# A fused attention kernel over image rows: two instructions reordered, one on GpSimd and one on VectorE

## Chip, core and metric

The kernel runs on one core of a Trainium2 chip. The metric is the device time of one execution in microseconds (us); lower is better. The engines are called PE (TensorE, the matrix engine; PEld is its weight load), DVE (VectorE), ACT (ScalarE), POOL (GpSimd) and SP (SyncE, which here issues all DMAs).

## What is computed

The input x has 64 images of 128 rows, 128 columns and 64 channels, in float32. Each image row (128 positions x 64 channels) is normalised and attends to itself:

```
xn = (x - moving_mean) * rsqrt(moving_var + 0.001) * gamma + beta
q, k, v = xn @ Wq + bq, xn @ Wk + bk, xn @ Wv + bv
attn = softmax(q @ k^T / 8)          # 128 x 128 for each image row
out = xn + (attn @ v) @ Wo + bo
```

## The kernel before

The weights are folded once at the start: the scores of a row come from g = (folded q-k matrix) x^T and x^T itself, and the output from u = probs x x followed by one folded matrix w_o. After that the kernel goes over 1024 groups of 8 image rows (GROUP = 8), with everything in float32.

Each of the five engines runs its own instruction stream, a function `step(r, t)` called for t = -3, -2, ..., and the streams meet only through semaphores. A step works on several groups at once, as a software pipeline. The order inside `step` is written by hand and is the order on that engine. `uses(r, n)` is the value that a semaphore must have reached for group n. Tiles have 2, 4 or 8 buffers, so a producer also waits until the reader of 2, 4 or 8 groups ago is done.

For group n the work is:

- SP loads x twice: as x_quads (four DMAs, blocks for the transposition) and as x_in. Its step is: quads of group t+4, x_in of group t+4, then the store of y of group t-3, for which it waits for y_found.
- DVE makes xT from x_quads (L440). PE multiplies it to g_ps (L521), and ACT copies it to g (L316). PE makes the scores of the 8 rows in score_ps (L494, 16 matmul passes).
- POOL makes x_weighted (L254), one product with two rows of weights: its first 64 channels are the normalised x, the other ones, with one constant column, are summed by DVE to a constant for each score row (L432, const_found). POOL adds out_bias to the first part: x_scaled_rows (L270).
- DVE takes the maximum of each score row (L407, max_found), adds the constant (L423, top_found), and turns it to the negative bias neg_top (L426, neg_top_found).
- ACT makes the exponentials with neg_top as bias and sums them (L294, 8 activations a group). PE transposes the probs in two halves (L481), ACT copies each half to probsT (L308, L323). PE multiplies to u_ps (L505), DVE copies it to uT (L416, u_kept), and PE multiplies uT by w_o: one of four parts at L529, the other three at L540, to o_ps.
- DVE multiplies by the reciprocal of the sums (L446) to attn (L401), POOL adds x_scaled_rows to y (L263, y_found), and SP stores it.

The order of PE in step t is: scores of t, u of t-2, first half of the transposes of t-1, g of t+1, first part of o of t-2, second half of the transposes of t-1, the other parts of o of t-2. The order of DVE is: L401 of t-3, L407 of t, L416 of t-2, L423 and L426 of t, L432 of t+1, L440 of t+2, L446 of t-2. The order of POOL is: L254 of t+2, L263 of t-3, L270 of t+2. L254 waits for x_loaded, for const_found of two groups before and for x_scaled of two groups before.

Of the kernel before, what the change touches and what calls it, by code (L numbers as in the profile page):

```python
# [6 lines left out]
ALU = mybir.AluOpType  # L7
# [10 lines left out]
def build(nc: bass.Bass, x, gamma, beta, mean, var, wq, bq, wk, bk, wv, bv, wo, bo, out):  # L18
    B, H, W, C = x.shape
    PAIRS = GROUP // 2  # L20
# [10 lines left out]
    with ExitStack() as ctx:  # L31
        def sb(name, shape, dtype=F32):
            return ctx.enter_context(nc.sbuf_tensor(name, shape, dtype))

        def psum(name, shape=(128, 512)):
            return ctx.enter_context(nc.psum_tensor(name, list(shape), F32))
# [4 lines left out]
        def sem_ring(name, size=SEMS):  # L41
            return [sem(f"{name}{i}") for i in range(size)]
# [6 lines left out]
        x_weighted = sb("x_weighted", [128, 2, GROUP, 2 * C + 1])  # L49
        x_scaled_rows = sb("x_scaled_rows", [128, 8, GROUP, C])  # L50
# [5 lines left out]
        uT = sb("uT", [128, 2, PAIRS, W])  # L56
# [32 lines left out]
        u_ps, g_ps, probsT_ps, o_ps = (psum(n) for n in ("u_ps", "g_ps", "probsT_ps", "o_ps"))  # L89
# [9 lines left out]
        u_made = sem_ring("u_made")  # L99
        o_made = sem_ring("o_made")  # L100
        xT_kept = sem_ring("xT_kept")
        g_kept = sem_ring("g_kept")
        u_kept = sem_ring("u_kept")
# [10 lines left out]
        x_weighed = sem_ring("x_weighed")  # L114
        x_scaled = sem_ring("x_scaled")
        y_found = sem_ring("y_found")
# [21 lines left out]
        def uses(r, n):  # L138
            k = n // SEMS + 1
            return 2 * r + k if isinstance(r, int) else r.uses[k]  # L140
# [9 lines left out]
        def load_uses(r, n):  # L150
            k = n // 8 + 1
            return DMA_INC * (r + k) if isinstance(r, int) else r.dma8[k]

        def group(r, n):
            return (r if isinstance(r, int) else r.r) * BODY + n

        def parts(n):
            return n % SEMS
# [13 lines left out]
        def exists(r, n, peeled):  # L172
            return not peeled or 0 <= group(r, n) < N
# [59 lines left out]
        @block.gpsimd  # L233
        def _(pool):
            nc.gpsimd.memset(ident[:], 0.0).then_inc(pool_const, 1)
            nc.gpsimd.memset(w_g[:], 0.0).then_inc(pool_const, 1)
            nc.gpsimd.memset(w_o[:], 0.0).then_inc(pool_const, 1)
            pool.wait_ge(pool_const, POOL_CONSTS)
            nc.gpsimd.affine_select(out=ident[:], in_=ident[:], compare_op=ALU.not_equal, fill=1.0, base=0,
                                    pattern=[[-1, 128]], channel_multiplier=1).then_inc(pool_const, 1)  # L240

            weights_b = row_weights[:, None, :, :].broadcast_to([128, GROUP, 2, C])
            bias_b = out_bias[:, None, :].broadcast_to([128, GROUP, C])
            pool.wait_ge(dve_setup, DVE_READY)

            def step(r, t, peeled):
                n = t + 2
                if exists(r, n, peeled):
                    s = parts(n)
                    pool.wait_ge(x_loaded[n % 8], load_uses(r, n))  # L250
                    if exists(r, n - 2, peeled):
                        pool.wait_ge(const_found[parts(n - 2)], uses(r, n - 2))
                        pool.wait_ge(x_scaled[parts(n - 2)], uses(r, n - 2))
                    nc.gpsimd.tensor_tensor(x_weighted[:, n % 2, :, 0:2 * C].rearrange("p s (h c) -> p s h c", h=2), x_in[:, n % 8, :, None, :].broadcast_to([128, GROUP, 2, C]),  # L254
                                            weights_b, ALU.mult).then_inc(x_weighed[s], 1)
                n = t - 3
                if exists(r, n, peeled):
                    s = parts(n)
                    pool.wait_ge(attn_kept[s], uses(r, n))
                    pool.wait_ge(x_scaled[s], uses(r, n))  # L260
                    if exists(r, n - 4, peeled):
                        pool.wait_ge(y_stored[s], dma_uses(r, n - 4))
                    nc.gpsimd.tensor_tensor(y[:, s], attn[:, s], x_scaled_rows[:, n % 8], ALU.add).then_inc(y_found[s], 1)  # L263
                n = t + 2
                if exists(r, n, peeled):
                    s = parts(n)
                    pool.wait_ge(x_weighed[s], uses(r, n))
                    if exists(r, n - 8, peeled):
                        pool.wait_ge(y_found[s], uses(r, n - 8))
                    nc.gpsimd.tensor_tensor(x_scaled_rows[:, n % 8], x_weighted[:, n % 2, :, 0:C], bias_b,  # L270
                                            ALU.add).then_inc(x_scaled[s], 1)

            pipeline(pool, step, dma=True)

# [55 lines left out]
        def _(dve):  # L330
# [50 lines left out]
            for h in range(2):  # L381
                p = slice(h * C, (h + 1) * C)
# [10 lines left out]
            def step(r, t, peeled):  # L393
                n = t - 3
                if exists(r, n, peeled):
                    s = parts(n)
                    dve.wait_ge(sum_inverted[s], uses(r, n))
                    dve.wait_ge(o_made[s], uses(r, n))
                    if exists(r, n - 4, peeled):
                        dve.wait_ge(y_found[s], uses(r, n - 4))  # L400
                    nc.vector.tensor_tensor(attn[:, s], o_rows, inv_sum[:, s, :, None].broadcast_to([128, GROUP, C]),  # L401
                                            ALU.mult).then_inc(attn_kept[s], 1)
                n = t
                if exists(r, n, peeled):
                    s = parts(n)
                    dve.wait_ge(scores_made[s], uses(r, n))
                    nc.vector.tensor_reduce(row_stat[:, s, :, ROW_MAX].rearrange("p (h k) -> p h k", h=2),  # L407
                                            score_ps[n % 2][:].rearrange("p h (k w) -> p h k w", k=PAIRS),
                                            AX_X, ALU.max).then_inc(max_found[s], 1)
                n = t - 2  # L410
                if exists(r, n, peeled):
                    s = parts(n)
                    dve.wait_ge(u_made[s], uses(r, n))
                    if exists(r, n - 2, peeled):
                        dve.wait_ge(o_made[parts(n - 2)], uses(r, n - 2))
                    nc.vector.tensor_copy(uT[:, n % 2], u_ps[:].rearrange("p (k w) -> p k w", k=PAIRS)) \  # L416
                        .then_inc(u_kept[s], 1)
                n = t
                if exists(r, n, peeled):
                    s = parts(n)  # L420
                    dve.wait_ge(max_found[s], uses(r, n))
                    dve.wait_ge(const_found[s], uses(r, n))
                    nc.vector.tensor_reduce(row_stat[:, s, :, NEG_SUM], row_stat[:, s, :, ROW_MAX:NEG_SUM], AX_X, ALU.add,  # L423
                                            negate=True).then_inc(top_found[s], 1)
                    dve.wait_ge(top_found[s], uses(r, n))
                    nc.vector.tensor_reduce(neg_top[:, s, :], row_stat[:, s, :, ROW_CONST:NEG_SUM + 1], AX_X,  # L426
                                            ALU.add).then_inc(neg_top_found[s], 1)
                n = t + 1
                if exists(r, n, peeled):
                    s = parts(n)  # L430
                    dve.wait_ge(x_weighed[s], uses(r, n))
                    nc.vector.tensor_reduce(row_stat[:, s, :, ROW_CONST], x_weighted[:, n % 2, :, C:2 * C + 1],  # L432
                                            AX_X, ALU.add).then_inc(const_found[s], 1)
                n = t + 2
                if exists(r, n, peeled):
                    s = parts(n)
                    dve.wait_ge(quads_loaded[s], quad_uses(r, n))
                    if exists(r, n - 4, peeled):
                        dve.wait_ge(scores_made[s], uses(r, n - 4))
                    nc.vector.transpose(xT[:, s].rearrange("p k w -> p (k w)"),  # L440
                                        x_quads[:, s].rearrange("p k w -> p (k w)")).then_inc(xT_kept[s], 1)
                n = t - 2
                if exists(r, n, peeled):
                    s = parts(n)
                    dve.wait_ge(probs_b_found[s], uses(r, n))
                    nc.vector.reciprocal(inv_sum[:, s, :], prob_sum[:, s, :]).then_inc(sum_inverted[s], 1)  # L446
# [118 lines left out]
```

## Time and profile before

| | |
|---|---|
| median of 3 runs | 5052.59 us (5052.57 to 5053.36) |
| the profiled execution | 5052.57 us, span 5050.8 us |
| groups | 1024 |
| PE, busy share of the span | 99% |
| POOL | 96% |
| ACT | 91% |
| DVE | 83% |
| DMA engines, mean | 82% |

The span runs from the first to the last instruction of the profiled execution. A busy share is an average over it: two engines at 99% and 96% may still leave only one that sets the pace. Which one does is read from the timeline and from the chain of work that ended last. In a timeline a row gives the start and the duration in us, the engine, the line, the tile written and the tiles read, how many instructions are merged (x1, x16), and in brackets how long the engine was idle before and what ended that. Matmuls are pipelined, and the end of a merged row of matmuls is modelled; their starts are of more use. An instruction on DVE, ACT or POOL may start a little before the one ahead of it ends.

### The profile page before, as it was taken

The numbers are of one execution on the slowest core, as the hardware profiler recorded it, in microseconds if no ns is written. First come the engines' busy times: TensorE is split into PE (matmuls) and PEld (weight loads), VectorE is DVE, ScalarE is ACT, GpSimd is POOL, SyncE is SP. The second block draws the span as 40 slices with busy tenths as digits, with TensorE's granted clock in tenths as the row PEclk, the third lists the DMA queues.
The fourth block names the chain that finished last, engine by engine and source line by source line (L and its number), as shares of the span: only waits on it lengthen the run. The fifth ranks groups of instructions, "written<-read, shape, count | busy, mean of one in ns | idle before, by whom it ended". The sixth has DMA issues, their size and how long they took to land.

```text
span 5050.8 us, 171699 instructions
## 1 busy us (share of the span) xinstructions
PE 5017.7 (99%) x51224; PEld 4097.2 (81%) x51224; DVE 4168.3 (83%) x8226; ACT 4619.3 (91%) x19460; POOL 4860.0 (96%) x3080
## 2 busy tenths in 40 slices
PE   7999999999999999999999999999999999999999
PEld 6888888888888888888888888888888888888887
DVE  6888888888888888888888888888888888888887
ACT  7999999999999999999999999999999999999998
POOL 7999999999999999999999999999999999999998
PEclk9999999999999999999999999999999999999999
DMA  7888888888888888888888888888888888888886
GB/s 136 161 161 161 161 161 161 161 161 161 160 161 160 161 161 161 161 161 161 161 161 160 162 160 161 161 160 161 160 161 161 161 161 161 161 161 161 161 161 136
DMA packets 4294235, 806.26 MB, mean 160 GB/s; under 512 B 4294208, under 2 KB 4294208, under 8 KB 4294208
## 3 DMA queue, kind: packets, MB, share of 16 engines
q1 hardware_dynamic: 4294208, 805.93, 82.2%
q8 instruction: 13, 0.21, 0.0%
q14 instruction: 14, 0.11, 0.0%
HBM read 537.10 MB, written 268.44 MB: 159 GB/s over the span
## 4 chain that ended last, share of the span: by engine, by line
PE 99%; issue 0%; DVE 0%; SPq 0%; POOL 0%; ACT 0%; DMA 0%; POOLq 0%; DVEq 0%; ACTq 0%
PE score_ps L494 22%; PE u_ps L505 21%; PE probsT_ps L481 21%; PE g_ps L521 17%; PE o_ps L540 14%; PE o_ps L529 4%; POOL y L263 0%; DMA bias_col<-in_L_conv_bv 0%; ACT probs L294 0%; PE u_ps L470 0%; SPq L180 0%; SPq L178 0%; SPq L182 0%; ACT g L316 0%; POOL x_weighted L254 0%
## 5 line engine op out<-in xcount | busy, mean ns | idle before, releaser
L294 ACT ACTIVATE probs<-score_ps,neg_top 128x128 f32<-128x128 f32 x8192 | 2935.6, 393 | 2.5 <-DVE neg_top L426 2.5
L254 POOL TENSOR_TENSOR x_weighted<-x_in,row_weights 128x1024 f32<-128x1024 f32 x1024 | 2424.9, 2368 | 173.0 <-POOL x_scaled_rows L270 66.8
L294 ACT ACTIVATION_READ_ACCUMULATOR probs<-score_ps,neg_top 128x1 f32 x8192 | 1894.7, 231 | 0.0
L407 DVE TENSOR_REDUCE row_stat<-score_ps 128x8 f32<-128x1024 f32 x1024 | 1255.4, 1226 | 353.2 <-PE score_ps L494 353.2
L263 POOL TENSOR_TENSOR y<-attn,x_scaled_rows 128x512 f32<-128x512 f32 x1024 | 1307.6, 1277 | 13.6 <-DVE attn L401 13.6
L481 PE MATMUL probsT_ps<-ident,probs 128*128 128x128 f32 x8192 | 1286.5, 280 | 0.7 <-ACT probsT L308 0.7
L270 POOL TENSOR_TENSOR x_scaled_rows<-x_weighted,out_bias 128x512 f32<-128x512 f32 x1024 | 1224.2, 1196 | 0.4
L494 PE MATMUL score_ps<-xT,g 64*128 64x128 f32 x16384 | 1190.8, 285 | 2.0 <-ACT g L316 2.0
L505 PE MATMUL u_ps<-probsT,x_in 128*64 128x128 f32 x16384 | 1120.5, 279 | 0.0
L494 PEld LDWEIGHTS score_ps<-xT,g 64*128 64x128 f32 x16384 | 994.6, 187 | 128.4 <-ACT g L316 5.3
L401 DVE TENSOR_TENSOR attn<-o_ps,inv_sum 128x512 f32<-128x512 f32 x1024 | 707.9, 691 | 467.1 <-DVE inv_sum L446 391.9
L481 PEld LDWEIGHTS probsT_ps<-ident,probs 128*128 128x128 f32 x8192 | 911.2, 141 | 177.2 <-issue 175.7
L521 PE MATMUL g_ps<-xT,w_g 128*128 128x512 f32 x2048 | 1050.3, 595 | 2.9 <-DVE xT L440 2.9
L505 PEld LDWEIGHTS u_ps<-probsT,x_in 128*64 128x64 f32 x16384 | 873.3, 136 | 124.2 <-ACT probsT L323 0.4
L308 ACT ACTIVATE probsT<-probsT_ps 128x512 f32<-128x512 f32 x1024 | 614.9, 600 | 391.1 <-PE probsT_ps L481 391.1
L540 PE MATMUL o_ps<-w_o,uT 128*128 128x128 f32 x6144 | 853.3, 275 | 0.0
L529 PEld LDWEIGHTS o_ps<-w_o,uT 128*128 128x128 f32 x2048 | 384.9, 188 | 494.0 <-DVE uT L416 287.5
L540 PEld LDWEIGHTS o_ps<-w_o,uT 128*128 128x128 f32 x6144 | 766.6, 192 | 0.0
L440 DVE STREAM_TRANSPOSE xT<-x_quads 128x512 f32<-128x512 f32 x1024 | 718.5, 702 | 0.0
L316 ACT ACTIVATE g<-g_ps,g_bias 128x512 f32<-128x512 f32 x1024 | 696.8, 680 | 15.9 <-PE g_ps L521 15.9
L432 DVE TENSOR_REDUCE row_stat<-x_weighted 128x8 f32<-128x520 f32 x1024 | 702.2, 686 | 1.7 <-POOL x_weighted L254 1.7
L416 DVE COPY uT<-u_ps 128x512 f32<-128x512 f32 x1024 | 696.4, 680 | 0.7 <-PE u_ps L505 0.7
(66 smaller groups left out, 1843.2 us busy)
## 6 DMA issues: line engine op xcount, KB each, us to landing
x_quads<-in_x SPq DMA_DIRECT2D x4096, 64.0 KB, 2.2
x_in<-in_x SPq DMA_DIRECT2D x1024, 256.0 KB, 2.9
out<-y SPq DMA_DIRECT2D x1024, 256.0 KB, 2.7
norm_row<-in_L_conv_gamma SPq DMA_DIRECT2D x1, 32.0 KB, 3.7
norm_row<-in_L_conv_beta SPq DMA_DIRECT2D x1, 32.0 KB, 3.7
norm_row<-in_L_conv_moving_mean SPq DMA_DIRECT2D x1, 32.0 KB, 4.2
norm_row<-in_L_conv_moving_var SPq DMA_DIRECT2D x1, 32.0 KB, 4.4
norm_row<-in_L_conv_bo SPq DMA_DIRECT2D x1, 32.0 KB, 4.7
```

The lines of the kernel that those rows point to most:

```text
L254: nc.gpsimd.tensor_tensor(x_weighted[:, n % 2, :, 0:2 * C].rearrange("p s (h c) -> p s h c", h=2), x_in[:, n % 8, :, None, :].broadcast_to ...
L263: nc.gpsimd.tensor_tensor(y[:, s], attn[:, s], x_scaled_rows[:, n % 8], ALU.add).then_inc(y_found[s], 1)
L270: nc.gpsimd.tensor_tensor(x_scaled_rows[:, n % 8], x_weighted[:, n % 2, :, 0:C], bias_b, ALU.add).then_inc(x_scaled[s], 1)
L294: last = nc.scalar.activation(probs[:, n % 2, q, :], score_ps[n % 2][:, q // PAIRS, q % PAIRS * W:(q % PAIRS + 1) * W], ACT.Exp, bias=neg_ ...
L401: nc.vector.tensor_tensor(attn[:, s], o_rows, inv_sum[:, s, :, None].broadcast_to([128, GROUP, C]), ALU.mult).then_inc(attn_kept[s], 1)
L407: nc.vector.tensor_reduce(row_stat[:, s, :, ROW_MAX].rearrange("p (h k) -> p h k", h=2), score_ps[n % 2][:].rearrange("p h (k w) -> p h k ...
L440: nc.vector.transpose(xT[:, s].rearrange("p k w -> p (k w)"), x_quads[:, s].rearrange("p k w -> p (k w)")).then_inc(xT_kept[s], 1)
L481: last = nc.tensor.transpose(probsT_ps[:, (q - first) * W:(q - first + 1) * W], probs[:, n % 2, q, :], ident[:])
L494: last = nc.tensor.matmul(score_ps[n % 2][:, h, k * W:(k + 1) * W], g[half, s, k, :], xT[half, s, k, :], start=True, stop=True)
L505: last = nc.tensor.matmul(u_ps[h * C:(h + 1) * C, k * W:(k + 1) * W], x_in[:, n % 8, PAIRS * h + k, :], probsT[:, n % 2, PAIRS * h + k, :] ...
L521: nc.tensor.matmul(g_ps[:], w_g_all, xT[:, s].rearrange("p k w -> p (k w)"), start=True, stop=True).then_inc(g_made[s], 1)
L540: last = nc.tensor.matmul(o_pairs[:, :, k, :], uT[:, n % 2, k, :], w_o_all, start=True, stop=True)
```

## The change

On POOL, the addition that makes x_scaled_rows of group t+2 (L270) moves ahead of the addition that makes y of group t-3 (L263); it now comes directly behind the product x_weighted of the same group (L254), which it reads. On DVE, the copy of u_ps to uT of group t-2 (L416) moves behind the two small reductions that make neg_top of group t (L423, L426). Operands, waits and semaphores of the moved instructions stay the same.

```diff
@@ POOL, step(r, t)
                     nc.gpsimd.tensor_tensor(x_weighted[:, n % 2, :, 0:2 * C].rearrange("p s (h c) -> p s h c", h=2), x_in[:, n % 8, :, None, :].broadcast_to([128, GROUP, 2, C]),
                                             weights_b, ALU.mult).then_inc(x_weighed[s], 1)
+                    pool.wait_ge(x_weighed[s], uses(r, n))
+                    if exists(r, n - 8, peeled):
+                        pool.wait_ge(y_found[s], uses(r, n - 8))
+                    nc.gpsimd.tensor_tensor(x_scaled_rows[:, n % 8], x_weighted[:, n % 2, :, 0:C], bias_b,
+                                            ALU.add).then_inc(x_scaled[s], 1)
                 n = t - 3
...
                     nc.gpsimd.tensor_tensor(y[:, s], attn[:, s], x_scaled_rows[:, n % 8], ALU.add).then_inc(y_found[s], 1)
-                n = t + 2
-                if exists(r, n, peeled):
-                    s = parts(n)
-                    pool.wait_ge(x_weighed[s], uses(r, n))
-                    if exists(r, n - 8, peeled):
-                        pool.wait_ge(y_found[s], uses(r, n - 8))
-                    nc.gpsimd.tensor_tensor(x_scaled_rows[:, n % 8], x_weighted[:, n % 2, :, 0:C], bias_b,
-                                            ALU.add).then_inc(x_scaled[s], 1)
@@ DVE, step(r, t), behind L407
-                n = t - 2
-                if exists(r, n, peeled):
-                    s = parts(n)
-                    dve.wait_ge(u_made[s], uses(r, n))
-                    if exists(r, n - 2, peeled):
-                        dve.wait_ge(o_made[parts(n - 2)], uses(r, n - 2))
-                    nc.vector.tensor_copy(uT[:, n % 2], u_ps[:].rearrange("p (k w) -> p k w", k=PAIRS)) \
-                        .then_inc(u_kept[s], 1)
                 n = t
...
                     nc.vector.tensor_reduce(neg_top[:, s, :], row_stat[:, s, :, ROW_CONST:NEG_SUM + 1], AX_X,
                                             ALU.add).then_inc(neg_top_found[s], 1)
+                n = t - 2
+                if exists(r, n, peeled):
+                    s = parts(n)
+                    dve.wait_ge(u_made[s], uses(r, n))
+                    if exists(r, n - 2, peeled):
+                        dve.wait_ge(o_made[parts(n - 2)], uses(r, n - 2))
+                    nc.vector.tensor_copy(uT[:, n % 2], u_ps[:].rearrange("p (k w) -> p k w", k=PAIRS)) \
+                        .then_inc(u_kept[s], 1)
                 n = t + 1
```

## Rows read from the trace of the kernel before

**Rows 1.** The page: busy time by engine, and the chain that ended last.

```profile
PE 5017.7 (99%) x51224; PEld 4097.2 (81%) x51224; DVE 4168.3 (83%) x8226; ACT 4619.3 (91%) x19460; POOL 4860.0 (96%) x3080
...
PE 99%; issue 0%; DVE 0%; SPq 0%; POOL 0%; ACT 0%; DMA 0%; POOLq 0%; DVEq 0%; ACTq 0%
```

**Rows 2.** Busy us by engine in 2000:3000: PE, PEld, DVE, ACT, POOL; then clock, DMA.

```profile
2000.00:3000.00 1000.00, 1000.00 (x10228) 817.28 (x10226) 830.35 (x1636) 921.88 (x3887) 970.20 (x614) 1.00 0.83 161
```

**Rows 3.** The timeline of one step in the middle, with the uT before it.

```profile
2502.44 0.68 DVE L416 COPY uT<-u_ps 128x512 f32<-128x512 f32 x1
...
2506.07 1.09 PE L505 MATMUL u_ps<-probsT,x_in 128*64 128x128 f32 x16
...
2506.19 1.23 DVE L407 TENSOR_REDUCE row_stat<-score_ps 128x8 f32<-128x1024 f32 x1 [0.35 <-PE score_ps L494]
...
2507.33 0.68 DVE L416 COPY uT<-u_ps 128x512 f32<-128x512 f32 x1
...
2507.79 0.60 ACT L308 ACTIVATE probsT<-probsT_ps 128x512 f32<-128x512 f32 x1 [0.38 <-PE probsT_ps L481]
...
2507.93 0.16 DVE L423 TENSOR_REDUCE row_stat<-row_stat 128x8 f32<-128x16 f32 x1
2508.06 0.19 PEld L529 LDWEIGHTS o_ps<-w_o,uT 128*128 128x128 f32 x1 [0.28 <-DVE uT L416]
2508.12 0.17 DVE L426 TENSOR_REDUCE neg_top<-row_stat 128x8 f32<-128x16 f32 x1
2508.21 0.69 DVE L432 TENSOR_REDUCE row_stat<-x_weighted 128x8 f32<-128x520 f32 x1
2508.32 0.37 ACT L294 ACTIVATE probs<-score_ps,neg_top 128x128 f32<-128x128 f32 x1
2508.45 0.39 PE L529 MATMUL o_ps<-w_o,uT 128*128 128x128 f32 x2
```

**Rows 4.** The timeline of the first step, DVE: no uT between L407 and L423.

```profile
33.14 1.23 DVE L407 TENSOR_REDUCE row_stat<-score_ps 128x8 f32<-128x1024 f32 x1 [2.13 <-PE score_ps L494]
...
34.40 0.17 DVE L423 TENSOR_REDUCE row_stat<-row_stat 128x8 f32<-128x16 f32 x1
...
34.60 0.17 DVE L426 TENSOR_REDUCE neg_top<-row_stat 128x8 f32<-128x16 f32 x1
34.69 0.68 DVE L432 TENSOR_REDUCE row_stat<-x_weighted 128x8 f32<-128x520 f32 x1
```

**Rows 5.** The timeline of the tail, where PE waits for uT.

```profile
5044.42 0.30 PEld L529 LDWEIGHTS o_ps<-w_o,uT 128*128 128x128 f32 x2 [1.03 <-DVE uT L416]
...
5044.64 0.75 PEld L540 LDWEIGHTS o_ps<-w_o,uT 128*128 128x128 f32 x6
5044.75 0.83 PE L540 MATMUL o_ps<-w_o,uT 128*128 128x128 f32 x6
```

**Rows 6.** The timeline of POOL in the first steps: the first has no y.

```profile
41.61 2.38 POOL L254 TENSOR_TENSOR x_weighted<-x_in,row_weights 128x1024 f32<-128x1024 f32 x1
...
44.07 1.18 POOL L270 TENSOR_TENSOR x_scaled_rows<-x_weighted,out_bias 128x512 f32<-128x512 f32 x1
...
45.21 2.37 POOL L254 TENSOR_TENSOR x_weighted<-x_in,row_weights 128x1024 f32<-128x1024 f32 x1
...
47.54 1.28 POOL L263 TENSOR_TENSOR y<-attn,x_scaled_rows 128x512 f32<-128x512 f32 x1
...
48.77 1.19 POOL L270 TENSOR_TENSOR x_scaled_rows<-x_weighted,out_bias 128x512 f32<-128x512 f32 x1
...
49.92 2.36 POOL L254 TENSOR_TENSOR x_weighted<-x_in,row_weights 128x1024 f32<-128x1024 f32 x1
```

**Rows 7.** The timeline of POOL in the middle step.

```profile
2507.68 1.21 POOL L270 TENSOR_TENSOR x_scaled_rows<-x_weighted,out_bias 128x512 f32<-128x512 f32 x1
...
2509.03 2.37 POOL L254 TENSOR_TENSOR x_weighted<-x_in,row_weights 128x1024 f32<-128x1024 f32 x1
```

**Rows 8.** The timeline and the page: an issue of x_in, and its time to landing.

```profile
2505.95 0.39 SPq L192 DMA_DIRECT2D x_in<-in_x  x1
...
x_in<-in_x SPq DMA_DIRECT2D x1024, 256.0 KB, 2.9
```

## The prediction

> **What bounds the kernel now.** I read the page first: it says which engine's work ends last. TensorE is busy 99% of the span, and the chain that ended last is TensorE for 99% of it [rows 1]. A busy share alone doesn't prove a bound, so the second view is the table of stretches. In 2000 to 3000 us TensorE is busy 1000.00 us of 1000.00, DVE 830.35, ACT 921.88, POOL 970.20, at a granted clock of 1.00 (the higher of the two levels, 2.4 GHz) [rows 2]. Two things follow. Nothing that only makes another engine earlier can shorten the steady part. And whatever makes TensorE wait once per group of 8 rows is paid some 1000 times: one step is 4.89 us long (uT starts at 2502.44 and again at 2507.33) [rows 3].
>
> The third view is the timeline of one step; the question is how late each input of TensorE may come. The order on TensorE is scores, u, first half of the probs transposes, g, the first fourth of o, second half of the transposes, the rest of o. The moved uT copy feeds the "first fourth of o" (L529). In [rows 3] uT ends at 2507.33+0.68 = 2508.01, the weight load of o starts 0.05 us later at 2508.06, and its matmul only at 2508.45, when the g matmuls have streamed through. A weight load runs ahead of its matmul, so I need its lead: in the tail of the kernel uT really does come last. There the weight load starts at 5044.42, the third one (L540) at 5044.64, and the third matmul at 5044.75. In the steady step the first matmul of o starts at 2508.45 and weight load and matmul run in pairs 0.11 apart, as 5044.64 and 5044.75 do [rows 5]. So an uncovered load puts 0.11 us between its start and its matmul. The load could therefore start at 2508.45-0.11 = 2508.34 without cost. **The slack of uT is 0.28 us.** (The 0.28 in the bracket of that load's row is something else, idle time of the load path ahead of it, and costs nothing now.)
>
> **DVE: uT moves behind the two small reductions.** Nothing is added or removed; each instruction still runs once a step. But the order changes what each wait hides. Before: max (L407), uT (L416), then L423 and L426. L423 needs the result of L407; L426 that of L423. L416 covered the first of these handoffs. Start to start in [rows 3]: L407 to L416 is 1.14 us, although L407 takes 1.23: an independent instruction starts some 0.09 before the end of the one ahead. L423 to L426 is 0.19 to 0.20 with a duration of 0.16 (0.17): a dependent one starts 0.03 after the end.
>
> The new order L407, L423, L426 without uT between is already in the trace: the first steps have no uT yet. There L407 to L423 is 34.40-33.14 = 1.26, L423 to L426 0.20, and L426 to the next independent instruction (L432) 0.09 [rows 4]. So uT will start 1.26+0.195+0.09 = 1.545 us after L407, instead of 1.14: **0.405 us later**. Two waits stand ahead of uT and one ahead of L432; both of uT's have been met by then (u's matmuls are through by 2506.07+1.09 = 2507.16, and o of two groups ago is a step old), so I give them nothing. Bounds of this term: 0.35 if small instructions overlap as long ones do in part; 0.49 if uT does not start before the end of L426 (0.17 instead of 0.09).
>
> **What is late next: TensorE.** 0.405 of lateness against 0.28 of slack. Worked as a loop, from the first u matmul (the moment that the scores have streamed): L407 starts 2506.19-2506.07 = 0.12 later; +1.545 to uT; +0.73 to the weight load of o (2507.33 to 2508.06); +0.11 to its matmul: 2.505. TensorE itself needs 2508.45-2506.07 = 2.38 for u, transposes and g [rows 3]. **Stall: 2.505-2.38 = 0.125 us a step.** It is not given back: behind the waiting load on TensorE stand the second half of the transposes, the rest of o and the next scores, and L407 of the next step waits for these scores. So the loop closes, every step is 0.125 longer, and the period becomes 5.015. Both moved instructions meet in 1022 of the 1024 groups: 1022 x 0.125 = 128 us.
>
> Bounds of the stall: below, if the load were to hide altogether, uT at +0.405 would leave 2.395-2.38 = 0.015; above, if the full duration of a load (0.19, L529) stood ahead of the matmul instead of 0.11, 0.205; with uT not overlapping L426, 0.21. I take 0.11, since the tail row has exactly this situation.
>
> The Trainium skill (VectorE: DVE Perf Modes, section The DRAIN you can't avoid) speaks against my price: eight chained copies took the same 13.88 us with a semaphore behind each as with one at the end, so a semaphore "costs nothing extra". Here the trace disagrees: 1.26 with the dependence against 1.14 without it for the same L407 [rows 3, 4], 0.12 us for one handoff. What the rule would make of the time is the first rival.
>
> **The other edges of the DVE move.** neg_top is ready 0.47 earlier (1.26+0.195+0.17 = 1.63 after L407 instead of 2508.12+0.17-2506.19 = 2.10). The first exponential starts at 2508.32, just behind it, but also behind the ACT copy L308 that ends at 2508.39 [rows 3]; so ACT gains at most some hundredths, and ACT is not the bound [rows 2]: worth nothing. L432 and all behind it start 0.6 us after uT: 1.545+0.60 = 2.145 after L407 instead of 2508.21-2506.19 = 2.02, 0.125 later, the same as the stall. DVE is idle for 17% of the time, 0.8 us a step [rows 2], so it stays covered.
>
> **POOL: x_scaled_rows (L270) moves ahead of y (L263).** Removed: y no longer stands between L254 and L270, so L270 waits bare for L254. The first steps, with no y yet, show the pair back to back: L254 at 41.61, L270 at 44.07, L254 at 45.21, so 2.46 and 1.14; y takes 48.77-47.54 = 1.23 start to start [rows 6]. POOL's own cycle becomes 2.46+1.14+1.23 = 4.83, where before it is 2.33+1.23+1.14 = 4.70. Both are under the step of 4.89, and further under 5.015. In the steady part POOL isn't free-running anyway: L270 ends at 2507.68+1.21 = 2508.89, L432 on DVE at 2508.21+0.69 = 2508.90, and L254 starts at 2509.03 [rows 3, 7]. The code makes L254 wait for const_found, so I read this gap as a wait for L432, though the profile names L270. Cover: 0.06 us on the old step, 0.185 on the new. Price: nothing; without the cover 1022 x the excess.
>
> Queues behind it: y ends 2.46+1.14+1.28 = 4.88 after L254 instead of 2.33+1.28 = 3.61, 1.27 later. SP waits for y before each store, and the four x_quads issues and one x_in issue stand behind that store, so all loads go out 1.27 later as well. The issue of x_in at 2505.95 lands 2.9 us later, at 2508.85 [rows 8]. It is for the L254 one step after that of 2509.03, at 2513.92 [rows 7]: 5.1 us of slack become 3.8. x_quads is issued ahead of x_in and read by L440 more than two steps later, so it has more. attn waits for y of four groups earlier. All of it: nothing. A gain from this part is excluded too, as TensorE never waits for POOL.
>
> **The sum.** The profiled execution took 5052.57 us (span 5050.8, 1.8 around it); the median of the three runs is 5052.59, so the same number serves for both. 5052.6 + 128 + 0 = **5181 us**, 2.5% slower. Start and tail may move by half a microsecond. A measurement of this kernel can tell 0.2% (10 us) from nothing.
>
> **Rivals.**
> 1. *Handoffs on DVE cost nothing* (the rule above). Then L407 to uT is 1.14, 0.07 for L423 (0.16 less 0.09) and 0.09, together 1.30, uT comes 0.16 later against 0.28 of slack, and TensorE never waits: 5052.6, the other side. It decides wherever uT's lateness stays under 0.28. Against it: both rows of handoffs. 0.05.
> 2. *The weight load hides under the g matmuls even when late*: stall 0.015, so 5068. For it: in the steady step load and matmul overlap freely. Against it: the tail row. 0.06.
> 3. *The uncovered part is larger*: the full 0.19 of a load, or uT starting only when L426 has ended: stall 0.205 to 0.21, 5262 to 5267. For it: no row has uT behind a short reduction. 0.06.
> 4. *POOL becomes the bound.* Its cycle is 4.74 plus the gap between L254's end and L270's start, 0.08 to 0.09 in the first steps. It decides only from a gap of 0.275 on. With 0.4 it would give 5.14 a step, 5052.6+1022 x 0.25 = 5308. Against it: five starting steps, of which rows 6 show one, all with under 0.1. 0.03.
> 5. *The forecast*, a stall of 0.08 to 0.188: 0.80.
>
> **How the numbers follow.** The predicted time is the forecast's, 5181. Its range is 5052.6+1022 x 0.08 = 5134 to 5052.6+1022 x 0.188 = 5245, and it leaves out the four rivals, 0.20 together. Rival 1 makes "within 0.2%", with a hundredth of it for a gain at start or tail by some effect not seen here: faster 0.01, same 0.04, slower 0.95.
>
> **What the changed profile would show.** uT starts 1.54 to 1.56 after L407, L423 1.26 after it. The weight load of L529 then starts about 2.40 after the first u matmul, and TensorE shows a new idle time ahead of L529, put down to uT, near 0.1 us each. TensorE's busy share falls to some 97 to 98%. The step is 5.0 to 5.03 us. L270 follows L254 by 2.46, y L270 by some 1.14; POOL's gap ahead of L254 stays or grows to about 0.2, and ends with L432. x_in is never waited for. The prediction is wrong if the lateness of uT is under 0.28 (no idle time on TensorE), or if idle time appears ahead of another TensorE line than L529, or if POOL has no gap left.

## The result, and the profile after

| | before | after |
|---|---|---|
| median | 5052.58 us (6 runs, 5052.53 to 5053.46) | 5187.49 us (6 runs, 5186.03 to 5188.87) |
| ratio to before | | 1.0266, 95% interval 1.0253 to 1.028 |
| span of the profiled execution | 5050.8 us | 5187.0 us |
| one step | 4.89 us | 5.02 us |

The change makes the kernel 2.7% slower. The forecast was 5181 us. The spans differ by 136.2 us, and over 1022 steps that is 0.133 us a step, where the forecast had 0.125. The line numbers of the changed kernel differ: L404 is the max reduction (before L407), L412 and L415 the small ones (L423, L426), L423 the uT copy (L416), L429 the reduction of x_weighted (L432), L526 the first part of o (L529), L259 x_scaled_rows (L270), L268 y (L263), L305 the ACT copy of the first half (L308).

The page of the changed kernel, busy time by engine and the chain that ended last, beside [rows 1]; under it one stretch of the table of stretches, beside [rows 2].

```profile
PE 5154.0 (99%) x51224; PEld 4019.4 (77%) x51224; DVE 4268.8 (82%) x8226; ACT 4587.1 (88%) x19460; POOL 4901.7 (94%) x3080
...
PE 99%; issue 0%; DVE 0%; POOL 0%; SPq 0%; DMA 0%; ACT 0%; POOLq 0%; DVEq 0%; ACTq 0%
```

```profile
2000.00:3000.00 1000.00, 1000.00 (x9957) 780.21 (x9958) 828.16 (x1593) 891.19 (x3784) 952.86 (x598) 1.00 0.81 157
```

Here a reader can go wrong. TensorE is again busy for 1000.00 of 1000 us and at 99% of the span, with the same clock of 1.00 and the same number of instructions, and yet it does 2.6% less: 9957 matmuls in these 1000 us against 10228 in [rows 2]. What fell visibly is the weight load, from 817.28 to 780.21, by 4.5% and thus by more than the work.

The timeline of the changed kernel in the middle shows where the time is, beside [rows 3].

```profile
2508.44 1.09 PE L502 MATMUL u_ps<-probsT,x_in 128*64 128x128 f32 x16
2508.56 1.23 DVE L404 TENSOR_REDUCE row_stat<-score_ps 128x8 f32<-128x1024 f32 x1 [0.35 <-PE score_ps L491]
...
2509.82 0.17 DVE L412 TENSOR_REDUCE row_stat<-row_stat 128x8 f32<-128x16 f32 x1
...
2510.02 0.17 DVE L415 TENSOR_REDUCE neg_top<-row_stat 128x8 f32<-128x16 f32 x1
...
2510.11 0.68 DVE L423 COPY uT<-u_ps 128x512 f32<-128x512 f32 x1
2510.16 0.60 ACT L305 ACTIVATE probsT<-probsT_ps 128x512 f32<-128x512 f32 x1 [0.55 <-PE probsT_ps L478]
2510.65 0.36 ACT L291 ACTIVATE probs<-score_ps,neg_top 128x128 f32<-128x128 f32 x1
2510.71 0.69 DVE L429 TENSOR_REDUCE row_stat<-x_weighted 128x8 f32<-128x520 f32 x1
2510.84 0.30 PEld L526 LDWEIGHTS o_ps<-w_o,uT 128*128 128x128 f32 x2 [0.69 <-DVE uT L423]
```

L404 to L412 is 1.26 us, L412 to L415 0.20, L415 to uT 0.09: uT starts 1.55 us after the max reduction, where it was 1.14. The weight load of o starts 2.40 us after the first u matmul. Before, it started 1.99 after it and the matmul 2.38 after it; now even the load is later than that.

The step before this one shows the matmul side; under it is the g row of the kernel before, in the step of [rows 3].

```profile
2504.93 1.02 PE L518 MATMUL g_ps<-xT,w_g 128*128 128x512 f32 x2
...
2505.82 0.30 PEld L526 LDWEIGHTS o_ps<-w_o,uT 128*128 128x128 f32 x2 [0.69 <-DVE uT L423]
2505.82 0.49 PE L526 MATMUL o_ps<-w_o,uT 128*128 128x128 f32 x2
...
2506.04 0.47 PEld L478 LDWEIGHTS probsT_ps<-ident,probs 128*128 128x128 f32 x4
2506.15 0.60 PE L478 MATMUL probsT_ps<-ident,probs 128*128 128x128 f32 x4
```

```profile
2507.59 1.02 PE L521 MATMUL g_ps<-xT,w_g 128*128 128x512 f32 x2
```

The matmul of L526 is drawn from 2505.82, the start of its load, but it can't begin there. The third matmul (the first of L478) starts at 2506.15, the spacing is 0.11, so the first one starts at 2505.93: 0.11 after its load, as in [rows 5]. The two g matmuls ahead of it are drawn too long as well: in the kernel before they are drawn for 1.02 us, but the matmul of o follows 0.86 after the first of them (2507.59 to 2508.45). So the drawing hides 0.11 us of a stall behind the early start of the o matmul and 0.16 in the length of the g matmuls, together more than the 0.133 of the changed kernel, and no idle time shows. The view of waits shows it on the load path instead (us in total, times, longest), first the kernel before, then the changed one.

```profile
PEld o_ps L529 <- DVE uT L416: 287.5, 1024, 1.0
PEld o_ps L529 <- issue: 206.5, 1021, 0.2
```

```profile
PEld o_ps L526 <- DVE uT L423: 709.6, 1024, 1.0
```

The sum grew by 709.6-287.5-206.5 = 215.6 us, which isn't the loss, since part of the load path's idle time was and is covered.

POOL in the changed kernel, beside [rows 6, 7]:

```profile
2506.51 2.36 POOL L254 TENSOR_TENSOR x_weighted<-x_in,row_weights 128x1024 f32<-128x1024 f32 x1
2508.94 1.19 POOL L259 TENSOR_TENSOR x_scaled_rows<-x_weighted,out_bias 128x512 f32<-128x512 f32 x1
2510.09 1.27 POOL L268 TENSOR_TENSOR y<-attn,x_scaled_rows 128x512 f32<-128x512 f32 x1
2511.53 2.35 POOL L254 TENSOR_TENSOR x_weighted<-x_in,row_weights 128x1024 f32<-128x1024 f32 x1 [0.16 <-issue]
```

x_weighted to x_scaled_rows is 2.43 us, and the next x_weighted starts 0.13 after the DVE reduction that frees its buffer (L429, 2510.71+0.69 = 2511.40), as before. POOL is not what sets the pace.

### The profile page after: what moved, and what is told of

Same layout as the page of the kernel before. It is cut to its first block, busy times and chain, and to the rows that moved or that the text cites. A ratio compares the mean times of both kernels' runs of the same rounds, so it can differ in the third digit from the quotient of the medians.

```text
span 5187.0 us, 171699 instructions
## 1 busy us (share of the span) xinstructions
PE 5154.0 (99%) x51224; PEld 4019.4 (77%) x51224; DVE 4268.8 (82%) x8226; ACT 4587.1 (88%) x19460; POOL 4901.7 (94%) x3080
## 4 chain that ended last, share of the span: by engine, by line
PE 99%; issue 0%; DVE 0%; POOL 0%; SPq 0%; DMA 0%; ACT 0%; POOLq 0%; DVEq 0%; ACTq 0%
PE score_ps L491 22%; PE probsT_ps L478 20%; PE u_ps L502 20%; PE g_ps L518 17%; PE o_ps L537 13%; PE o_ps L526 7%; POOL y L268 0%; DMA bias_col<-in_L_conv_bv 0%; PE u_ps L467 0%; DVE row_stat L404 0%; SPq L180 0%; POOL x_weighted L254 0%; SPq L178 0%; SPq L182 0%; ACT g L313 0%
## 5 line engine op out<-in xcount | busy, mean ns | idle before, releaser
L254 POOL TENSOR_TENSOR x_weighted<-x_in,row_weights 128x1024 f32<-128x1024 f32 x1024 | 2423.8, 2367 | 176.7 <-issue 100.7
L291 ACT ACTIVATION_READ_ACCUMULATOR probs<-score_ps,neg_top 128x1 f32 x8192 | 1852.0, 226 | 0.0
L404 DVE TENSOR_REDUCE row_stat<-score_ps 128x8 f32<-128x1024 f32 x1024 | 1255.1, 1226 | 354.2 <-PE score_ps L491 354.2
L268 POOL TENSOR_TENSOR y<-attn,x_scaled_rows 128x512 f32<-128x512 f32 x1024 | 1304.0, 1273 | 14.0 <-DVE attn L398 14.0
L259 POOL TENSOR_TENSOR x_scaled_rows<-x_weighted,out_bias 128x512 f32<-128x512 f32 x1024 | 1216.7, 1188 | 90.7 <-POOL x_weighted L254 20.2
L478 PE MATMUL probsT_ps<-ident,probs 128*128 128x128 f32 x8192 | 1287.3, 280 | 0.3 <-ACT probsT L305 0.3
L305 ACT ACTIVATE probsT<-probsT_ps 128x512 f32<-128x512 f32 x1024 | 611.8, 597 | 559.3 <-PE probsT_ps L478 559.3
L478 PEld LDWEIGHTS probsT_ps<-ident,probs 128*128 128x128 f32 x8192 | 911.1, 141 | 176.7 <-issue 176.7
L526 PEld LDWEIGHTS o_ps<-w_o,uT 128*128 128x128 f32 x2048 | 304.9, 188 | 709.6 <-DVE uT L423 709.6
L537 PEld LDWEIGHTS o_ps<-w_o,uT 128*128 128x128 f32 x6144 | 766.9, 192 | 0.0
L429 DVE TENSOR_REDUCE row_stat<-x_weighted 128x8 f32<-128x520 f32 x1024 | 702.5, 686 | 1.7 <-POOL x_weighted L254 1.7
L423 DVE COPY uT<-u_ps 128x512 f32<-128x512 f32 x1024 | 699.2, 683 | 1.0 <-PE u_ps L502 0.7
```

The source lines that it names most:

```text
L291: last = nc.scalar.activation(probs[:, n % 2, q, :], score_ps[n % 2][:, q // PAIRS, q % PAIRS * W:(q % PAIRS + 1) * W], ACT.Exp, bias=neg_ ...
L478: last = nc.tensor.transpose(probsT_ps[:, (q - first) * W:(q - first + 1) * W], probs[:, n % 2, q, :], ident[:])
L537: last = nc.tensor.matmul(o_pairs[:, :, k, :], uT[:, n % 2, k, :], w_o_all, start=True, stop=True)
```

## The experiments

Seven kernels, each with 4 to 11 runs. The first four ran beside one set of runs of the kernel before (median 5053.54 us, 27 runs), the last three beside another (5053.82, 7 runs). A new measurement is compared with its own set.

**One part at a time.** The first kernel has the hunk of DVE alone, the second that of POOL alone.

```diff
# e1_dve_only: POOL as in the kernel before; DVE as changed
# e2_pool_only: DVE as in the kernel before; POOL as changed
```

> Only uT moves behind the two small reductions; x_scaled_rows stays behind y on POOL. Theory (uT is 0.41 us late against 0.28 us of slack, and the rest of the loop waits): all of the loss is here, a step of 5.02 us, 5187 us. Rival (the exposed wait of x_scaled_rows for x_weighted on POOL, or the store that leaves 1.27 us later, carries part of the loss): between 5053 and 5187 us.

Measured: 5188.07 us, ratio 1.0268 (1.0252 to 1.0284).

> Only x_scaled_rows moves ahead of y on POOL; the order of DVE is that of the kernel before. Theory: POOL's own cycle rises from 4.70 to 4.83 us, still 0.06 under the step of 4.89 us, and the later stores and loads have over 3 us of slack: 5052.6 us within 0.2%. Rival (POOL becomes the bound when its gap between x_weighted and x_scaled_rows is over 0.15 us in the steady part): 5052.6 + 1022 us x the excess, so 5104 us at a gap of 0.2 us.

Measured: 5053.27 us, ratio 1.0 (0.9991 to 1.0009). The timeline of POOL alone changed, in the first steps that have a y and in the middle:

```profile
54.52 2.37 POOL L254 TENSOR_TENSOR x_weighted<-x_in,row_weights 128x1024 f32<-128x1024 f32 x1
...
59.35 2.37 POOL L254 TENSOR_TENSOR x_weighted<-x_in,row_weights 128x1024 f32<-128x1024 f32 x1
...
64.19 2.38 POOL L254 TENSOR_TENSOR x_weighted<-x_in,row_weights 128x1024 f32<-128x1024 f32 x1
...
69.08 2.37 POOL L254 TENSOR_TENSOR x_weighted<-x_in,row_weights 128x1024 f32<-128x1024 f32 x1
```

```profile
2499.95 2.37 POOL L254 TENSOR_TENSOR x_weighted<-x_in,row_weights 128x1024 f32<-128x1024 f32 x1
2502.40 1.19 POOL L259 TENSOR_TENSOR x_scaled_rows<-x_weighted,out_bias 128x512 f32<-128x512 f32 x1
...
2504.84 2.38 POOL L254 TENSOR_TENSOR x_weighted<-x_in,row_weights 128x1024 f32<-128x1024 f32 x1
```

The whole loss is in the DVE hunk and none of it in the POOL hunk. POOL's free cycle is 4.83 to 4.84 us in the first steps, as long as it can catch up; then it falls in with the 4.89 of TensorE. The cover is 0.05 us, and it was enough. Both POOL rivals fall: from x_weighted to x_scaled_rows it is 2.45 us in this step of the steady part, as in the first steps (over the whole trace it is under 2.47 in seven steps of eight and 2.53 in the eighth), and stores and loads that go out later cost nothing.

**How much lateness is free.** uT between the two small reductions:

```diff
                     nc.vector.tensor_reduce(row_stat[:, s, :, NEG_SUM], ...).then_inc(top_found[s], 1)
+                n = t - 2
+                ... (waits and copy of uT)
+                n = t
                     dve.wait_ge(top_found[s], uses(r, n))
                     nc.vector.tensor_reduce(neg_top[:, s, :], ...).then_inc(neg_top_found[s], 1)
-                n = t - 2
-                ... (waits and copy of uT)
```

> As the changed kernel, but uT stands between the two small reductions instead of behind both. Theory: uT starts 1.26 + 0.07 = 1.33 us after the max reduction, 0.19 us later than in the kernel before and inside the slack of 0.28 us, so TensorE does not wait: 5052.6 us. If lateness were paid from its first tenth on, without slack: 5052.6 + 1022 x 0.19 = 5247 us or, scaled to the measured loss of 135 us for 0.41 us, 5115 us.

Measured: 5053.25 us, ratio 1.0 (0.999 to 1.0009). Its timeline:

```profile
2501.22 1.09 PE L505 MATMUL u_ps<-probsT,x_in 128*64 128x128 f32 x16
2501.34 1.23 DVE L404 TENSOR_REDUCE row_stat<-score_ps 128x8 f32<-128x1024 f32 x1 [0.35 <-PE score_ps L494]
...
2502.68 0.68 DVE L420 COPY uT<-u_ps 128x512 f32<-128x512 f32 x1
...
2503.42 0.37 PEld L529 LDWEIGHTS o_ps<-w_o,uT 128*128 128x128 f32 x2 [0.49 <-DVE uT L420]
2503.60 0.39 PE L529 MATMUL o_ps<-w_o,uT 128*128 128x128 f32 x2
```

uT starts 1.34 after the max reduction, 0.20 later than before. The weight load is put down to uT with 0.49 us of waiting, more than the 0.28 of [rows 3], and still the matmul starts 2.38 after the first u matmul, exactly as in the kernel before. So idle time on the load path ahead of o says nothing by itself; what counts is whether the load starts more than 0.11 before the matmul's turn.

**Double the suspected cost.** uT behind the reduction of x_weighted as well:

```diff
                     nc.vector.tensor_reduce(neg_top[:, s, :], ...).then_inc(neg_top_found[s], 1)
-                (uT of t-2)
                 n = t + 1
                     nc.vector.tensor_reduce(row_stat[:, s, :, ROW_CONST], x_weighted..., ...).then_inc(const_found[s], 1)
+                (uT of t-2)
```

> As the changed kernel, but uT stands behind the next reduction (row_stat from x_weighted) as well, 0.60 us later still. Theory (a loop over uT, the first part of o, the scores and the max reduction, closed at every step): each further us of lateness is paid in full, stall 0.13 + 0.60 = 0.73 us a step, 5187 + 1022 x 0.60 = 5800 us. Rival (the loss of the change is a fixed cost of a wait on TensorE or is shared with slack elsewhere): well under 5800 us; 5187 us if it is a fixed cost.

Measured: 5799.2 us, ratio 1.1475 (1.1456 to 1.1495). Its timeline and its stretch:

```profile
2498.84 1.23 DVE L404 TENSOR_REDUCE row_stat<-score_ps 128x8 f32<-128x1024 f32 x1 [0.35 <-PE score_ps L491]
...
2500.99 0.68 DVE L429 COPY uT<-u_ps 128x512 f32<-128x512 f32 x1
...
2501.73 0.30 PEld L526 LDWEIGHTS o_ps<-w_o,uT 128*128 128x128 f32 x2 [1.29 <-DVE uT L429]
2501.73 0.49 PE L526 MATMUL o_ps<-w_o,uT 128*128 128x128 f32 x2 [0.47 <-DVE uT L429]
```

```profile
2000.00:3000.00 1000.00, 917.31 (x8897) 696.62 (x8895) 739.22 (x1423) 816.17 (x3382) 849.33 (x535) 1.00 0.72 140
```

With the four orders there is a line, each stall being the span less 5050.8, over 1022:

| kernel | uT after the max reduction | later than before | stall a step |
|---|---|---|---|
| before | 1.14 | 0 | 0 |
| uT between | 1.34 | 0.20 | 0.00 (span 5050.9) |
| changed | 1.55 | 0.41 | 0.133 (span 5187.0) |
| uT later | 2.15 | 1.01 | 0.731 (span 5798.3) |

The first 0.28 us of lateness are free, and behind that each hundredth is paid in full: 0.41-0.28 = 0.13, 1.01-0.28 = 0.73. This excludes a fixed price of a wait. Here TensorE shows idle time too, but 0.47 of 0.73: the drawing hides about 0.27 of the stall again, by the same 0.16 and 0.11.

**Is it the moment of the first weights, or DVE's order?** The changed order, with the copy split:

```diff
-                    nc.vector.tensor_copy(uT[:, n % 2], u_ps[:].rearrange(...)).then_inc(u_kept[s], 1)
+                    nc.vector.tensor_copy(uT[:, n % 2, 0:1], u_ps[:, 0:W].rearrange(...)).then_inc(u_first[s], 1)
+                    nc.vector.tensor_copy(uT[:, n % 2, 1:PAIRS], u_ps[:, W:PAIRS * W].rearrange(...)).then_inc(u_kept[s], 1)
...
-                    pe.wait_ge(u_kept[s], uses(r, n))      # ahead of the first part of o
+                    pe.wait_ge(u_first[s], uses(r, n))
...
+                    pe.wait_ge(u_kept[s], uses(r, n))      # ahead of the other three
```

> As the changed kernel, but the copy to uT is two instructions: the first fourth (128 columns), on which alone the first part of o waits, and the other three fourths. Theory: the first piece ends about 1.55 + 0.29 = 1.84 us after the start of the max reduction, so its weight load can start 1.89 after it against 2.15 allowed; no stall, 5052.6 us, although DVE has one instruction more. Rival (what costs is the order on DVE or its load, not the moment at which the first part of o gets its weights): 5187 us or more.

Measured: 5053.45 us, ratio 1.0 (0.9991 to 1.0009). Its timeline:

```profile
2501.99 1.23 DVE L405 TENSOR_REDUCE row_stat<-score_ps 128x8 f32<-128x1024 f32 x1 [0.35 <-PE score_ps L494]
...
2503.54 0.28 DVE L424 COPY uT<-u_ps 128x128 f32<-128x128 f32 x1
...
2503.74 0.55 DVE L426 COPY uT<-u_ps 128x384 f32<-128x384 f32 x1
2503.87 0.19 PEld L529 LDWEIGHTS o_ps<-w_o,uT 128*128 128x128 f32 x1 [0.29 <-DVE uT L424]
```

The order is the changed one (uT starts 1.55 after the max reduction), DVE has 1024 instructions more, and the whole loss is gone. What costs is only the moment at which the first part of o gets its weights.

**What is late next.** The changed order, with the first part of o behind the second half of the transposes on TensorE:

```diff
-                    nc.tensor.matmul(o_pairs[:, :, 0, :], uT[:, n % 2, 0, :], w_o_all, ...)   # with its waits
                 n = t - 1
...
                     transposed_probs(n, HALF).then_inc(probsT_b_made[s], 1)
+                    nc.tensor.matmul(o_pairs[:, :, 0, :], uT[:, n % 2, 0, :], w_o_all, ...)   # with its waits
```

> As the changed kernel, but on TensorE the first part of o stands behind the second half of the transposes of the probs. uT then has 0.44 us more. Theory: the wait for uT is gone, and the next wait shows: the transposes need ACT's copy of the first half, which ends 0.06 us before the g matmuls have streamed, plus 0.05 to the weight load and 0.11 to the matmul: a stall of 0.10 us, 5052.6 + 1022 x 0.10 = 5155 us, with the idle time of the load path ahead of the transposes and put down to ACT. Rival (ACT's copy is in time): 5052.6 us. Rival (uT is not what the changed kernel waits for): 5187 us or more.

Measured: 5167.9 us, ratio 1.0227 (1.021 to 1.0244), where 5155 was expected. The loss turned into the other wait, as expected, but 0.112 a step instead of 0.10. Its timeline:

```profile
2503.83 0.60 ACT L305 ACTIVATE probsT<-probsT_ps 128x512 f32<-128x512 f32 x1 [0.52 <-PE probsT_ps L478]
...
2504.54 0.42 PEld L478 LDWEIGHTS probsT_ps<-ident,probs 128*128 128x128 f32 x4 [0.72 <-issue]
...
2504.93 0.30 PEld L532 LDWEIGHTS o_ps<-w_o,uT 128*128 128x128 f32 x2
```

The weight load of the transposes starts at 2504.54, 0.11 after the end of ACT's copy (2503.83+0.60 = 2504.43). I had taken the 0.05 that DVE's uT shows. With that alone the stall would be 0.16. But the second term was too large: four weight loads of the transposes take 0.42 us here and 0.47 in the changed kernel, where nothing waits (2506.04), and the load of o starts 0.39 after the first of them. The first load takes 0.06 us and not 0.11, the mean over 600 steps as well. So 0.06 is taken off for the copy's early end, and 0.11 and 0.06 come on: 0.11 us. The idle time is put down to "issue" and not to ACT, so the name was not as expected either. The load of o, which waited 0.69 us in the changed kernel, no longer waits for uT. The place of the first part of o in the hand-made order thus bridges ACT's copy.

**Is the gap behind the max reduction idle time?** The changed order, with the reciprocal in the gap:

```diff
                                             AX_X, ALU.max).then_inc(max_found[s], 1)
+                (reciprocal of t-2, with its wait)
                 n = t
...
-                (reciprocal of t-2, at the end of the step)
```

> As the changed kernel, but the reciprocal of the sums (128x8, 0.16 us) moves into the place between the max reduction and the first small reduction. Theory: of the 1.26 us from the max reduction to the small one that reads it, the last 0.12 us are idle waiting for the result, so an independent short instruction there delays nothing: uT still starts 1.55 us after the max reduction, 5187 us. Rival (this is not idle time of DVE): uT 0.07 to 0.16 us later, 5260 to 5350 us.

Measured: 5197.89 us, ratio 1.0286 (1.0268 to 1.0303). Its timeline:

```profile
2503.31 1.23 DVE L404 TENSOR_REDUCE row_stat<-score_ps 128x8 f32<-128x1024 f32 x1 [0.35 <-PE score_ps L491]
...
2504.45 0.19 DVE L411 RECIPROCAL inv_sum<-prob_sum 128x8 f32<-128x8 f32 x1
...
2504.57 0.17 DVE L417 TENSOR_REDUCE row_stat<-row_stat 128x8 f32<-128x16 f32 x1
...
2504.86 0.68 DVE L428 COPY uT<-u_ps 128x512 f32<-128x512 f32 x1
```

The reciprocal starts 1.14 after the max reduction, and the small reduction still 1.26 after it; uT stays at 1.55. So the last 0.12 us are waiting, and a short instruction fits in. The rival's least price was 73 us more. The kernel is 10 us slower than the changed one all the same, and the trace shows where. One step in eight looks like this:

```profile
2644.19 1.23 DVE L404 TENSOR_REDUCE row_stat<-score_ps 128x8 f32<-128x1024 f32 x1 [0.35 <-PE score_ps L491]
...
2645.45 0.17 DVE L417 TENSOR_REDUCE row_stat<-row_stat 128x8 f32<-128x16 f32 x1
2645.66 0.17 DVE L420 TENSOR_REDUCE neg_top<-row_stat 128x8 f32<-128x16 f32 x1
2645.83 0.69 DVE L428 COPY uT<-u_ps 128x512 f32<-128x512 f32 x1
...
2649.31 1.23 DVE L404 TENSOR_REDUCE row_stat<-score_ps 128x8 f32<-128x1024 f32 x1 [0.25 <-PE score_ps L491]
```

The small reductions come as in the other steps (1.26 after the max reduction, then 0.21), but uT starts 1.64 after it, and the step takes 5.12 us instead of 5.02. That is paid in 125 of the 1024 steps, some 12 us. The loop of the kernel holds eight steps; why its last one delays uT only with this order isn't shown.

## Why the prediction was right, and where it missed

- **TensorE sets the pace, and a wait once a step is paid once a step.** Right: the table of four orders, and 5799.2 us where 5800 was expected.
- **The price of the DVE order, 0.405 us.** Right. The row of the first step [rows 4] carried over to the steady state: 1.26, 0.20 and 0.09 in the changed kernel, 0.41 in all. The bounds for uT behind a short reduction (0.35, 0.49) were not needed: its start overlaps as L432's did, by 0.08 (2510.02+0.17 = 2510.19 against 2510.11).
- **The slack of 0.28, and 0.11 from load to matmul.** Right, and the step on which most hung. The tail [rows 5] had the case. By the Trainium skill (TensorE: Matmul & The Clock Gate, section LDWEIGHTS (loading the stationary operand)) a load takes its number of columns over 1.2 in ns, an estimated 107 ns for 128; the trace agrees for o, with 0.11 between load and matmul when nothing covers it, while the transposes with o behind them show 0.06. The duration of 0.19 that a load shows is not its price; with it the kernel would have taken 5262 us.
- **The stall.** Mis-sized by 0.008 us: 0.133 instead of 0.125 a step, 136 us instead of 128. Means over 600 steps in the middle of the trace place it. uT starts 1.551 after the max reduction, where the sum had 1.545, since the two small reductions stand 0.204 apart and not 0.195. The load of o starts 0.736 after uT, where the sum had 0.73. The other terms are within 0.005 of theirs.
- **Handoffs that cost nothing** (the rule of VectorE: DVE Perf Modes in the Trainium skill, section The DRAIN you can't avoid) would have given 5052.6. It falls here: L404 to L412 is 1.26 us in the changed kernel, while the reciprocal put into the gap, which doesn't read the result, starts after 1.14.
- **POOL worth nothing.** Right, by POOL alone changed: 5053.27 against 5053.54. Its free cycle was forecast at 4.83 and is 4.83 to 4.84.
- **ACT gains some hundredths that are worth nothing.** Right: the first exponential starts 0.49 after the copy (2510.16 to 2510.65) instead of 0.53.
- **What the changed profile would show.** Wrong in one sign. I expected TensorE's busy share to fall to 97 to 98% and idle time near 0.1 us ahead of L529. It stayed at 99%, and no such idle time is shown on PE; it stands on PEld. The stall was there, the view could not show it. The prediction had named missing idle time on TensorE as a sign that it was wrong; taken alone that sign would have misled, since the lateness of 0.41 and the count of matmuls show the stall. The Trainium skill (Trainium Kernel Development and Optimization, section Performance Expectations) says that matmul busy time is a bad measure of how close a kernel is to roofline and the weight load's a good one. Here the first stayed at 1000.00, and the second fell from 817.28 to 780.21.

## What to carry to other kernels

Two instructions that are both cheap and both needed soon are not interchangeable: ask of each when its reader needs it, and put the one with less slack first. Take the slack from the reader's turn, less the uncovered lead of a load, and the lateness from a place in the same trace where the order is already the new one (the first and the last steps of a software pipeline are such places). If a late input feeds a loop on the bounding engine, split it so that the first reader gets its share early: here a quarter of the copy removed all of the loss.

## What the runs showed of the hardware

- A dependent instruction on DVE starts 0.12 us later than an independent one behind the same 1.23 us reduction (1.26 against 1.14). On POOL it looks the same: x_weighted to an independent successor 2.33 us, to one that reads it 2.43 to 2.46 in the rows shown. There the two successors are different instructions, so the handoff alone isn't shown.
- A stall on TensorE of 0.13 us a step leaves its drawn busy time at 1000.00 of 1000; of a stall of 0.73 only 0.47 are shown. The count of matmuls in a fixed stretch tells it (10228, 9957 and 8897).
- A weight load that waits started 0.05 us after the end of a DVE copy, and 0.11 after that of an ACT copy. Its matmul could follow 0.11 after it for o, and the transposes' own followed 0.06 after it.
